# A graph network's attention layer: run sums as one accumulated product a block, square roots by Heron's steps on VectorE

## The chip, the cores and the metric

One core of one Trainium2 chip runs the whole program in a single launch. The metric is the device time of one execution in microseconds (us). The kernel before takes 4303.54 us, the median of three runs (4303.48 to 4307.41).

## What is computed

Four graph layers run one after the other on N = 3125 nodes with D = 128 features and E = 103125 edges, which are sorted by their target `dst`, about 33 to a target. Only layer 0, an attention layer with H = 8 heads, is touched:

```
q_dst = Q[dst] + rel_q[edge_type]
k_src = K[src] + rel_k[edge_type] + (time_emb @ Wt + bt)
euclid = sum(q_dst * k_src, -1) / sqrt(DH) * decay
man_dist = norm(m[src] - m[dst])
logits = alpha * euclid - (1 - alpha) * hyp_beta * man_dist * decay
seg_max = segment_max(logits, dst);  ex = exp(logits - seg_max[dst])
agg = segment_sum(v_src * ex / segment_sum(ex, dst)[dst], dst)
```

Then follow a projection, two layer norms and a feed-forward part, and layers 1 to 3.

## The kernel before, in words

**Tiles and blocks.** The sorted edges are cut into 808 tiles of 128 (`TT`), one edge to a partition, and these into 101 blocks of `TPB` = 8 tiles (`NBLK`). A "run" is a stretch of edges of one target within a tile. Layer 0 computes sums, denominators and maxima of each run first and joins runs that cross tiles afterwards.

**The engines.** Nothing is scheduled by a tool: each engine has its own hand-written program (`pool_l0_windows`, `dve_l0_windows`, `act_l0_windows`, `pe_l0_windows`, `sp_l0_windows`), and semaphores tie them together. Iteration n of each loop works on four blocks at once: n (decay network, window of target rows), n-1 (products, squares, logits), n-2 (run maxima, exponentials, comparison) and n-3 (messages, run sums).

**GpSimd** (`pool_l0_windows`, L1218) gathers the source rows of block n, one indirect DMA for each tile (L1200), into a ring of four blocks. Before the seventh gather it raises the eight squared distances of block n-2 to the power 0.5 (`pool_w_distances`, L1238), and before the first it waits until the messages of block n-4 are formed (`gs_used`).

**VectorE** (`dve_l0_windows`) forms the messages of block n-3 (L1870), adds, subtracts and multiplies the gathered rows against TensorE's products in PSUM (`dve_w_scores`, L1880, L1882, L1884, once for each half block), does the decay product and two scans for the run maxima (L1916 to L1922), compares the targets of edges within a tile (`dve_same_half`, L1854, once for each half), sums over the head's columns (L1931), takes the low part of the window (L1890), waits for the distances and ends with the logits (L1938 to L1940).

**TensorE** (`pe_l0_windows`) makes the attribute product and the picks of target rows for each half block (`pe_w_products`, L2451 and L2459), turns the logits into rows (L2479), spreads the target numbers (`pe_same_half`, L2420), sums the runs (`pe_sums`, L2443 and L2444: for each pair of tiles two products of 128 edges by 136 columns into one bank, four times a block, alternating two banks), runs the decay network (L2486, L2508), and in `pe_keep_busy` (L2434) multiplies three times into a bank nobody reads:

```python
def pe_keep_busy(e, k):
    e.wait_ge(g.addend_used, 2 * k + 2)
    for _ in range(3):
        e.matmul(bank[0][:, :], ident[:, :], Wt4[:, :], start=True, stop=True)
```

**ScalarE** squares the differences (L1394), makes the pick matrices (L1411, L1418), takes the exponentials and copies each pair of sums out of PSUM (`act_sums`, L1380, four times a block). **SyncE** stores 1024 rows a block to `y_rows` (`sp_store_sums`, L921): the comparison matrix has a row for each edge, so each edge's row holds the sum of its run and any edge of the run can be read back.

**Positions.** Beside the loop, `dve_positions` counts for each node where its edges end: 25 blocks with two operations over the 808 tiles (L1823, L1824), then 25 blocks with a gather of 128 keys on GpSimd and two operations on them (L1830, L1831). The starts of the nodes are the ends of their predecessors: `sp_positions` writes the ends to memory in node order and reads them back shifted by one (L967, L971, L972), between the loop's own loads on the same queue. After the loop `pool_join` gathers each node's last row from `y_rows`, and `sp_join` reads the last edge of each tile.

Of the kernel before, what the change touches and what calls it, by code (L numbers as in the profile page):

```python
# [15 lines left out]
P = 128  # L16
# [8 lines left out]
TPB = 8  # L25
# [28 lines left out]
WIN = P - NET  # L54

# [77 lines left out]
class Signals:  # L133


    def __init__(self, sem):
# [143 lines left out]
        self.d_out = sem("d_out")  # L280

# [112 lines left out]
def program(nc, a, out):  # L394
    ctx = ExitStack()
    with ctx:
# [22 lines left out]
        y_rows = {L: dram(f"y_rows{L}", [EW, W_Y[L]]) for L in (0, 1, 3)}  # L419
        c_rows = {L: dram(f"carry_rows{L}", [TT, W_Y[L]]) for L in (0, 1, 3)}  # L420
# [81 lines left out]
        tlog = [c_.take(4 * P, TPB * H).rearrange("p (t f) -> p t f", t=4) for _ in range(2)]  # L502
        RING_IX = 3
# [30 lines left out]
        tile_ix = sb("tile_ix", [P, NB], I32)  # L534
        npos = sb("npos", [P, 8, NB])
# [23 lines left out]
        half_row = weights0[:, 8 * D + NBLK:8 * D + NBLK + TPB]  # L559
# [401 lines left out]
        def sp_positions(e, near):  # L961
            e.dma_start(first_pos[near], row_bc(first_last[0, 0:TT])).then_inc(g.d_pos, 16)
            e.dma_start(last_row, row_bc(first_last[1, 0:TT])).then_inc(g.d_pos, 16)
            for _ in range(2 * NB + 2):
                yield
# [9 lines left out]
        def sp_l0_windows(e):  # L975
# [11 lines left out]
            for n in range(NBLK + 3):  # L987
# [7 lines left out]
                if 0 <= n - 1 < NBLK:  # L995
                    sp_load_runs(e, n - 1, H, 0)
                    sp_load_keys(e, n - 1, dst_hl, 0)
                if n >= 3:
                    sp_store_sums(e, 0, n - 3, 0)

        def sp_l0_any(e):
# [21 lines left out]
            for _ in sp_positions(e, False):  # L1023
                pass

        def sp_join(e, L, j, phase, layers):
            YE, CE, LR = rows_of(L)
# [3 lines left out]
            lasts = y_rows[L].rearrange("(t e) w -> t e w", e=P)[:, P - 1, :]  # L1031
            e.dma_start(LR[:, 0:TC - 1, :], lasts[0:(TC - 1) * P, :].rearrange("(c p) w -> p c w", p=P)).then_inc(g.d_ends, 16)
            e.dma_start(LR[0:REST, TC - 1, :], lasts[(TC - 1) * P:TT, :]).then_inc(g.d_ends, 16)
            e.wait_ge(g.join_back, 6 * (j + 1) if L != 3 else 14)
# [183 lines left out]
        def pool_l0_windows(e):  # L1218
            positions = pool_positions(e, True)
            for n in range(NBLK + 3):  # L1220
                next(positions, None)
                if n < NBLK:
                    if n >= RING:
                        e.wait_ge(g.gs_used, n - RING + 1)
                        e.wait_ge(g.dist_ready, n - RING + 1)
# [4 lines left out]
                elif n - 2 < NBLK:  # L1230
                    pool_w_distances(e, n - 2)

        def pool_w_distances(e, k):
            d2 = small[k % 2][:, 1, 0:TPB]
            if k == 0:
                e.wait_ge(g.l0_prep, 2)
            e.wait_ge(g.squares, 2 * k + 2)
            e.tensor_tensor(d2, d2, half_row, ALU.pow).then_inc(g.dist_ready, 1)  # L1238

        def pool_l0_any(e):  # L1240
# [9 lines left out]
            for _ in pool_positions(e, False):  # L1250
                pass

        def pool_join(e, L, j, phase, layers):
            YE, CE, _ = rows_of(L)
# [3 lines left out]
            for b in range(NB):  # L1258
                pool_gather(e, YE[:, b, :], y_rows[L], end_ix[:, b:b + 1], g.d_nodeg)
# [111 lines left out]
        SUM_BANKS, SUM_BANKS_W = (5, 7), (1, 7)  # L1371
# [47 lines left out]

        def act_l0_windows(e):  # L1420
# [5 lines left out]
            for n in range(NBLK + 3):  # L1426
# [11 lines left out]
                if b3:  # L1438
                    act_sums(e, i3, D + H, 0, 0, y_stored(i3, 0), SUM_BANKS_W)
# [8 lines left out]
                if b3:  # L1448
                    act_sums(e, i3, D + H, 1, 0, y_stored(i3, 0), SUM_BANKS_W)
                if b1:  # L1450
                    act_w_squares(e, i1, 1)
                if b2:
                    e.wait_ge(g.max_cols, i2 + 1)
                    if i2 >= 2:
                        e.wait_ge(g.sums_pe, 4 * (i2 - 1))
                        e.wait_ge(g.d_y[s2], 16 * (i2 // 2))
                    e.activation(msg[s2][:, :, D:D + H], v3(bank[6][:, 2 * P:2 * P + R]), ACT.Copy).then_inc(g.exp_ready, 1)
                    e.activation(ybuf[s2][:, :, D + H:D + 2 * H], v3(bank[6][:, P:P + R]), ACT.Copy).then_inc(g.max_copied, 1)
                if b3:
                    act_sums(e, i3, D + H, 2, 0, y_stored(i3, 0), SUM_BANKS_W)  # L1460
# [2429 lines left out]
```

## Time and profile before

| | |
|---|---|
| median of 3 runs | 4303.54 us |
| profiled execution, own time | 4303.84 us |
| its span, first to last instruction | 4302.1 us |
| mean granted TensorE clock | 0.891 of 2.4 GHz |
| busy: PE, DVE, ACT, POOL | 78%, 75%, 48%, 52% of the span |
| layer 0's loop | about 166 to 1534 us of the span |
| chain of waits, shares of the span | PE 33%, DVE 24%, POOL 21% |

In the profile PE is TensorE, PEld its weight loads, DVE VectorE, ACT ScalarE, POOL GpSimd and SPq the queue of SyncE. A row of a timeline has start and duration in us, engine, line, operation, output<-inputs, shapes and count, and in brackets the idle time before it and what ended it. A timeline's durations overlap a little where operations follow each other, so what an operation takes from its engine is read as the distance to the next one's start. The TensorE clock is granted at one of two levels, 1.0 (2.4 GHz) and 0.5 (1.2 GHz); a mean lies between.

### The profile page before, as it was taken

Reading aid. Unit: us, or ns where it says so; the run is one execution under the profiler, and the core shown is the slowest. Engines: PE = TensorE matmul, PEld = TensorE weight load, DVE = VectorE, ACT = ScalarE, POOL = GpSimd, SP = SyncE. Lnnn points to the kernel's source line nnn. Section 1 sums busy time; section 2 is a strip of 40 time slices with the busy share of each in tenths; the row PEclk is TensorE's granted clock in tenths of the full one; section 3 lists DMA queues with packets and bytes.
Section 4 is the critical chain, followed back from the end, with each engine's and each line's share of the span. In section 5 each row is a group of like instructions: output and inputs, shape, how many; then the busy total and the mean of one; then the engine's idle time right before and its main releaser. Section 6 shows DMA issues by size and latency. Waiting matters only on the chain.

```text
span 4302.1 us, 86569 instructions
## 1 busy us (share of the span) xinstructions
PE 3349.1 (78%) x31445; PEld 2746.6 (64%) x31445; DVE 3220.5 (75%) x6328; ACT 2083.6 (48%) x6017; POOL 2220.2 (52%) x2554
## 2 busy tenths in 40 slices
PE   1389889879999936177856788857899999779995
PEld 1155555545555524177745678744899999679995
DVE  5488877767777734799957887767666666779997
ACT  2366655546666613499944576730322222234443
POOL 0277788858888750088822200000455555458883
PEclk7699999989999968588877899978999999989998
DMA  4677777778888720100002211123344444223331
GB/s 89 212 208 216 211 207 209 206 162 232 229 228 229 216 67 1 42 13 14 13 10 95 80 40 48 40 100 117 114 129 124 127 122 128 85 68 128 127 128 66
DMA packets 387384, 524.58 MB, mean 122 GB/s; under 512 B 85571, under 2 KB 315269, under 8 KB 386815
## 3 DMA queue, kind: packets, MB, share of 16 engines
q1 hardware_dynamic: 332799, 354.60, 27.8%
q0 software_dynamic: 54144, 164.25, 14.2%
q8 instruction: 258, 4.23, 0.4%
q14 instruction: 183, 1.50, 0.1%
HBM read 407.61 MB, written 111.07 MB: 121 GB/s over the span
## 4 chain that ended last, share of the span: by engine, by line
PE 33%; DVE 24%; POOL 21%; issue 11%; ACT 5%; DMA 4%; SPq 2%; DVEq 0%; POOLq 0%; ACTq 0%
POOL arena_a L1200 16%; PE psum L3726 5%; POOL arena_c L1238 4%; PE psum L3742 4%; PE psum L3677 4%; PE psum L3675 4%; PE psum L3642 2%; PE psum L3701 2%; PE psum L3724 2%; PE psum L3314 2%; DVE arena_a L3222 2%; PE psum L3673 2%; DVE arena_c L3215 1%; DVE msg_parts L3464 1%; DVE Hn L3192 1%
## 5 line engine op out<-in xcount | busy, mean ns | idle before, releaser
L1200 POOL DMA_INDIRECT arena_a<-src_table,src_tix x808 | 832.2, 1030 | 429.6 <-issue 387.8
L3446 POOL TENSOR_SCALAR node_hot<-arena_c 128x128 fp32r<-128x128 f32 x575 | 365.4, 646 | 903.3 <-DVE arena_c L3334 566.8
L3464 DVE SCALAR_TENSOR_TENSOR msg_parts<-psum,msg_parts 128x512 fp32r<-128x512 f32 (+2 forms) x644 | 425.6, 661 | 259.4 <-ACT msg_parts L3613 226.4
L3164 POOL TENSOR_SCALAR node_hot_dst<-arena_c 128x128 fp32r<-128x128 f32 x587 | 382.2, 667 | 123.9 <-DVE arena_c L3568 67.9
L3613 ACT ACTIVATE msg_parts<-psum 128x512 fp32r<-128x512 f32 (+2 forms) x325 | 186.2, 573 | 520.6 <-PE psum L3677 520.6
L3675 PE MATMUL psum<-arena_c,arena_a 128*128 128x128 bf16 x3675 | 406.4, 220 | 0.0
L3677 PE MATMUL psum<-arena_c,arena_a 128*128 128x128 bf16 x3675 | 406.4, 220 | 0.0
L1394 ACT ACTIVATE arena_a<-arena_a 128x128 f32<-128x128 f32 x808 | 239.2, 297 | 195.5 <-DVE arena_a L1882 195.3
L3673 PE MATMUL psum<-src_tix,arena_a 128*128 128x128 bf16 x1225 | 272.4, 222 | 71.0 <-DVE arena_a L3350 37.2
L3042 PE MATMUL psum<-arena_a,arena_c 128*128 128x150 f32 x1800 | 291.3, 329 | 39.9 <-ACT arena_c L2984 39.7
L3628 ACT ACTIVATE msg_parts<-psum 128x512 fp32r<-128x512 f32 (+1 forms) x319 | 185.2, 581 | 260.4 <-PE psum L3726 260.4
L3042 PEld LDWEIGHTS psum<-arena_a,arena_c 128*128 128x128 f32 x1800 | 280.5, 222 | 45.1 <-ACT arena_c L2984 43.8
L3726 PE MATMUL psum<-arena_c,arena_a 128*128 128x128 bf16 x3675 | 308.9, 219 | 0.0
L2434 PE MATMUL psum<-weights,ident 128*128 128x512 f32 x606 | 279.1, 597 | 0.1
L3314 PE MATMUL psum<-arena_a,arena_c 128*128 128x129 f32 x1250 | 201.1, 307 | 84.9 <-DVE arena_c L3215 84.8
L2981 ACT ACTIVATE arena_c<-arena_c,arena_b 128x128 f32<-128x128 f32 x850 | 251.1, 386 | 28.5 <-DVE arena_b L2895 28.5
L3675 PEld LDWEIGHTS psum<-arena_c,arena_a 128*128 128x128 bf16 x3675 | 258.1, 98 | 0.0
L1380 ACT ACTIVATE arena_c<-psum 128x272 f32<-128x272 f32 x404 | 157.5, 390 | 207.8 <-PE psum L2444 201.8
L3726 PEld LDWEIGHTS psum<-arena_c,arena_a 128*128 128x128 bf16 x3675 | 258.0, 98 | 0.0
L2443 PE MATMUL psum<-arena_c 128*128 128x136 f32 x808 | 186.8, 314 | 91.1 <-DVE arena_c L1870 91.0
L3677 PEld LDWEIGHTS psum<-arena_c,arena_a 128*128 128x128 bf16 x3675 | 257.7, 98 | 0.0
L2443 PEld LDWEIGHTS psum<-arena_c 128*128 128x128 f32 x808 | 135.7, 198 | 183.3 <-DVE arena_c L1870 111.4
(599 smaller groups left out, 10095.6 us busy)
## 6 DMA issues: line engine op xcount, KB each, us to landing
y_rows<-arena_c SPq DMA_DIRECT2D x101, 576.0 KB, 4.2
arena_a<-bucket_rows SPq DMA_DIRECT2D x150, 384.0 KB
arena_b<-near_keys SPq DMA_DIRECT2D x101, 252.0 KB
arena_a<-bucket_rows SPq DMA_DIRECT2D x50, 448.0 KB
arena_a<-bucket_lists SPq DMA_DIRECT2D x25, 896.0 KB
pair_counts<-arena_c SPq DMA_DIRECT2D x25, 800.0 KB
arena_a<-bucket_lists SPq DMA_DIRECT2D x25, 704.0 KB
arena_a<-src_table,src_tix POOLq DMA_INDIRECT x808
```

The costliest lines, as they stand in the source:

```text
L1200: e.indirect_dma_start(out_, None, table, bass.IndirectOffsetOnAxis(ap=idx, axis=0)).then_inc(sem, 16)
L2434: e.matmul(bank[0][:, :], ident[:, :], Wt4[:, :], start=True, stop=True)
L2443: e.matmul(bank[bk][:, 0:w], same[s][:, t, :], msg[s][:, t, 0:w], start=True, stop=True)
L3042: put = e.matmul(bank[2 + s][:, 0:3 * KT], hot_pos[s][:, j, :], routed_v[s][:, j, :, :].rearrange("p f k -> p (f k)"), start=(j == 0), sto ...
L3164: return e.tensor_scalar(node_hot3[at % RING_H][:, i, :], iota_row, dst_lo[:, b, t:t + 1], None, ALU.is_equal)
L3314: put = e.matmul(bank[6 + b % 2][:, 0:D + 1], expd[b % 2][:, k, :], H1[:, k, :], start=(k == 0), stop=(k == NB - 1))
L3446: return e.tensor_scalar(node_hot[at % RING_M][:, i, :], iota_row, src_lo[:, b, 2 * k + j:2 * k + j + 1], None, ALU.is_equal)
L3464: e.scalar_tensor_tensor(out=to[:, 1, 0:nt, :], in0=bank[at % 4][:, 0:nt * P].rearrange("p (t f) -> p t f", f=P), scalar=0.0, in1=to[:, 0, ...
L3673: e.matmul(to, attr_rows[s][:, c_], Wc12, start=True, stop=False)
L3675: e.matmul(to, row_hot[0][s][:, c_], A3[:, part, sb_ * D:(sb_ + 1) * D], start=False, stop=False)
L3677: put = e.matmul(to, row_hot[1][s][:, c_], B3[:, part, b * D:(b + 1) * D], start=False, stop=(part == 2))
L3726: put = e.matmul(to, src_rows3[s][:, c_], A3[:, part, k * D:(k + 1) * D], start=False, stop=(part == 2))
```

## The change

Eight edits, all in layer 0:

1. **Run sums.** The comparison matrix of a block no longer has a row for each edge but 112 rows (`RES`) numbered by the target modulo 112, 8 rows for runs that began in an earlier tile, and 8 rows for the last run of each tile. TensorE sums all eight tiles of a block into one bank (`pe_run_sums`, 8 products of 144 columns, accumulated), ScalarE copies once (`act_run_sums`), and SyncE stores 120 rows to `run_sums` and 8 to `last_sums` (`sp_store_runs`). `pe_same_half`, its key loads, `pe_sums` and `act_sums` leave the loop.
2. **Comparison.** `dve_run_rows` compares the row number of each edge with the numbers 0 to 127 held in PSUM, in two operations after the second half's scores, where `dve_same_half` stood in two places. The row numbers of all edges are formed once before the loop (`dve_run_columns`, on 808 columns, with four products of TensorE).
3. **Maxima.** ScalarE copies the maxima to `max_w`; VectorE multiplies them by a mask of first edges ahead of the messages.
4. **Square roots.** GpSimd's power goes. VectorE guesses the root by halving the bits and does two Heron steps, eight columns wide, ahead of the logits.
5. **`pe_keep_busy`** goes with the rest of the order in `pe_l0_windows`.
6. **Positions.** The ends are shifted by one node with a product (a rotated identity) and two copies, and the three DMAs of `sp_positions` go. Eleven small operations more compute `run_ix`.
7. **After the loop** the gathers of the nodes' rows read `run_sums` by `run_ix`, and the tile ends come from `last_sums`.
8. **The test** that chooses this path asks for targets of a block within 111 of its first, before within 125.

```diff
-                        if t == 3 * TPB // 4 and n >= 2:
-                            pool_w_distances(e, n - 2)
                         pool_gather(e, GS[n % RING][:, t, :], src0, ...
...
+            e.tensor_tensor(msg_w[s][:, :, D + H:D + 2 * H], v3(max_w[s]), bc(first_col[...], 2, H), ALU.mult)
...
+        def dve_run_rows(e, k):
+            e.tensor_tensor(same[s][:, :, 0:RES_ALL], bc(row_col[:, at], 2, RES_ALL), bc(row_no_p[:, 0:RES_ALL], 1, TPB), ALU.is_equal)
+            e.tensor_tensor(same[s][:, :, RES_ALL:P], bc(last_col[:, at], 2, TPB), bc(row_no_p[:, RES_ALL:P], 1, TPB), ALU.is_equal).then_inc(g.same_ready, 2)
...
-                    dve_same_half(e, i2, 0, dst_col, 0)
                 if b1:
                     dve_w_scores(e, i1, 1)
                 if b2:
-                    dve_same_half(e, i2, 1, dst_col, 0)
+                    dve_run_rows(e, i2)
...
+                    own.step(e.tensor_scalar(guess.bitcast(I32), d2.bitcast(I32), 0.5, ROOT_BITS, ALU.mult, ALU.add))
+                    own.mark(e.reciprocal(other, guess))
                 if b0:
                     dve_w_low(e, i0)
                 if b1:
-                    e.wait_ge(g.dist_ready, i1 + 1)
+                    own.settle()
+                    own.mark(e.tensor_tensor(other, other, d2, ALU.mult))
+                    own.mark(e.tensor_tensor(v3(eu), v3(eu), bc(hrow[:, 1, :], 1, TPB), ALU.mult))
+                    own.settle()
+                    own.step(e.tensor_tensor(guess, guess, other, ALU.add))
+                    own.step(e.reciprocal(other, guess))
+                    own.step(e.tensor_tensor(other, other, d2, ALU.mult))
+                    own.step(e.scalar_tensor_tensor(out=guess, in0=guess, scalar=0.25 * ROOT_TRIM ** 2, in1=other, op0=ALU.mult, op1=ALU.add))
...
+        def pe_run_sums(e, k):
+            s = k % 2
+            e.wait_ge(g.gs_used, k + 1)
+            e.wait_ge(g.same_ready, 2 * (k + 1))
+            if k:
+                e.wait_ge(g.sums_out, 4 * k)
+            for t in range(TPB):
+                rows = e.matmul(bank[SUM_BANKS_W[s]][:, 0:WMAX], same[s][:, t, :], msg_w[s][:, t, :], start=(t == 0), stop=(t == TPB - 1))
+            rows.then_inc(g.sums_pe, 4)
...
-                    pe_sums(e, i3, D + H, 0, 0, SUM_BANKS_W)
+                    pe_run_sums(e, i3)
...
-                if b1:
-                    pe_keep_busy(e, i1)
```

TensorE's rows of one block before, from the logits turned into rows (L2479) to the next block's first attribute product (L2451). The sums L2443 and L2444 stand in four places:

```order
L2479 MATMUL psum<-ident,arena_c 64x128
L2443 MATMUL psum<-arena_c 128x136
L2444 MATMUL psum<-arena_c 128x136
L2486 MATMUL psum<-arena_c,arena_b 128x512
L2420 MATMUL psum<-arena_c,hilo_w 128x512
L2451 MATMUL psum<-weights,arena_c 128x512
L2459 MATMUL psum<-win_parts_52,pick_w_49 128x256 x8
L2443 MATMUL psum<-arena_c 128x136
L2444 MATMUL psum<-arena_c 128x136
L2495 MATMUL psum<-ident,arena_c 128x64
L2496 MATMUL psum<-ident,arena_c 128x64
L2420 MATMUL psum<-arena_c,hilo_w 128x512
```

The same place with the change (L2596 is the turn, L2571 the run sums, L2602 the decay network's first layer, L2553 and L2561 attributes and picks, L2607 and L2608 the turns back, L2613 the second layer):

```order
L2596 MATMUL psum<-ident,arena_c 64x128
L2571 MATMUL psum<-arena_c 128x144 x8
L2602 MATMUL psum<-arena_c,arena_b 128x512
L2553 MATMUL psum<-weights,arena_c 128x512
L2561 MATMUL psum<-win_parts_53,pick_w_50 128x256 x8
L2607 MATMUL psum<-ident,arena_c 128x64
L2608 MATMUL psum<-ident,arena_c 128x64
L2613 MATMUL psum<-arena_b 64x128 x4
```

All eight sums now stand ahead of the second half's attribute product and picks, where two stood, and the rows L2434 x3 that followed the last L2420 are gone.

VectorE's rows at the end of a block before, from the second half's last product (L1884) to the next block's messages (L1870):

```order
L1884 TENSOR_TENSOR arena_a<-arena_a,psum 128x4x128
L1854 TENSOR_TENSOR arena_c<-psum,dst_col 128x512
L1931 TENSOR_REDUCE arena_c<-arena_a 128x64
L1890 TENSOR_TENSOR win_parts_52<-arena_b,win_parts_52 128x256
L1938 TENSOR_TENSOR arena_c<-arena_c,hrow 128x64
L1939 TENSOR_TENSOR arena_c<-arena_c,hrow 128x64
L1940 TENSOR_TENSOR arena_c<-arena_c 128x64
```

With the change (from L1977, the same product, to L1926, the masked maxima ahead of the messages):

```order
L1936 TENSOR_TENSOR arena_c<-arena_c,psum 128x8x120
L1937 TENSOR_TENSOR arena_c<-arena_c,psum 128x8x8
L2029 TENSOR_REDUCE arena_c<-arena_a 128x64
L2032 TENSOR_SCALAR arena_c<-arena_c 128x8
L2033 RECIPROCAL arena_c<-arena_c 128x8
L1983 TENSOR_TENSOR win_parts_53<-arena_b,win_parts_53 128x256
L2038 TENSOR_TENSOR arena_c<-arena_c 128x8
L2039 TENSOR_TENSOR arena_c<-arena_c,hrow 128x64
L2041 TENSOR_TENSOR arena_c<-arena_c 128x8
L2042 RECIPROCAL arena_c<-arena_c 128x8
L2043 TENSOR_TENSOR arena_c<-arena_c 128x8
L2044 SCALAR_TENSOR_TENSOR arena_c<-arena_c 128x8
```

Behind them stand L2047, L2048 and L1926, three operations of 128x64. Seven operations of 128x8 are new.

## Rows read from the trace of the kernel before

**Rows 1.** Late blocks: us; busy PE, PEld, DVE, ACT, POOL; clock, DMA share, GB/s
```profile
1105.10:1495.40 390.30, 364.29 (x1795) 231.97 (x1793) 306.26 (x608) 259.16 (x928) 315.50 (x289) 1.00 0.81 228
```

**Rows 2.** GpSimd's power L1238, one a block, in three stretches: first and last start
```profile
L1238 POOL TENSOR_TENSOR arena_c<-arena_c,weights x24: 1661/1858/1912, 221.9 to 521.5; 128x8 f32<-128x8 f32 x24
...
L1238 POOL TENSOR_TENSOR arena_c<-arena_c,weights x24: 1666/1675/1686, 549.8 to 868.5; 128x8 f32<-128x8 f32 x24
...
L1238 POOL TENSOR_TENSOR arena_c<-arena_c,weights x33: 1666/1676/1685, 1105.1 to 1495.4; 128x8 f32<-128x8 f32 x33
```

**Rows 3.** Waits, 1105.1 to 1495.4: us in total, times, longest us
```profile
DVE arena_c L1938 <- POOL arena_c L1238: 78.2, 32, 2.6
```

**Rows 4.** Timeline of VectorE over one early block
```profile
406.90 0.22 DVE L1940 TENSOR_TENSOR arena_c<-arena_c 128x64 f32<-128x64 f32 x1
407.05 0.63 DVE L1823 TENSOR_SCALAR arena_b<-dst_tix,node_id 128x808 f32<-128x808 f32 x1
...
408.74 1.23 DVE L1870 TENSOR_TENSOR arena_c<-arena_a,arena_c 128x1024 f32<-128x1024 f32 x1
409.88 0.68 DVE L1880 TENSOR_TENSOR arena_a<-arena_a,psum 128x512 f32<-128x512 f32 x1
...
413.30 0.68 DVE L1854 TENSOR_TENSOR arena_c<-psum,dst_col 128x512 f32<-128x512 f32 x1
413.90 0.67 DVE L1880 TENSOR_TENSOR arena_a<-arena_a,psum 128x512 f32<-128x512 f32 x1
414.50 0.67 DVE L1882 TENSOR_TENSOR arena_a<-arena_a,psum 128x512 f32<-128x512 f32 x1
```

**Rows 5.** Timeline of VectorE, two small chained operations
```profile
933.99 0.18 DVE L1840 TENSOR_SCALAR npos<-npos 128x25 f32<-128x25 f32 x1
934.20 0.18 DVE L1841 TENSOR_SCALAR npos<-npos 128x25 f32<-128x25 f32 x1
```

**Rows 6.** Groups by form, whole span: VectorE's smallest reciprocals
```profile
L3200 DVE RECIPROCAL dst_tix<-dst_tix 128x1 f32<-128x1 f32 x25 | 4.1, 164 | 0.9
...
L1639 DVE RECIPROCAL stat<-stat 128x25 f32<-128x25 f32 x7 | 2.2, 314 | 0.2
```

**Rows 7.** Timeline of TensorE, a block with half clock
```profile
332.39 0.50 PE L2443 MATMUL psum<-arena_c 128*128 128x136 f32 x2 [1.70 <-DVE arena_c L1870]
...
334.65 2.62 PE L2459 MATMUL psum<-win_parts,pick_w 128*128 128x256 f32 x8
```

**Rows 8.** Timeline of TensorE, a block at full clock
```profile
650.71 0.50 PE L2443 MATMUL psum<-arena_c 128*128 128x136 f32 x2 [0.71 <-DVE arena_c L1870]
...
652.59 1.40 PE L2459 MATMUL psum<-win_parts,pick_w 128*128 128x256 f32 x8
...
655.09 0.50 PE L2443 MATMUL psum<-arena_c 128*128 128x136 f32 x2
...
655.66 2.74 PE L2434 MATMUL psum<-weights,ident 128*128 128x512 f32 x6
```

**Rows 9.** Timeline of TensorE, the block after, half clock for longer
```profile
664.76 0.82 PE L2443 MATMUL psum<-arena_c 128*128 128x136 f32 x2 [1.33 <-DVE arena_c L1870]
...
668.02 2.69 PE L2459 MATMUL psum<-win_parts_last,pick_w_last 128*128 128x256 f32 x8
```

**Rows 10.** Busy time and clock, one us inside the block of rows 7
```profile
334.00:335.00 1.00, 1.00 (x3) 0.40 (x2) 0.97 (x4) 1.00 (x7) 0.81 (x1) 0.50 1.02 270
```

**Rows 11.** Timeline of GpSimd where the positions are written and read back
```profile
918.81 1.67 POOL L1238 TENSOR_TENSOR arena_c<-arena_c,weights 128x8 f32<-128x8 f32 x1 [13.38 <-ACT arena_a L1394]
...
937.00 0.95 POOL L1200 DMA_INDIRECT arena_a<-src_table,src_tix  x1 [14.06 <-DVE arena_c L1870]
```

**Rows 12.** Timeline of SyncE's queue at the same place
```profile
902.30 29.97 SPq L972 DMA_DIRECT2D npos<-end_pos  x1
```

**Rows 13.** Timeline of VectorE at the loop's start
```profile
191.51 0.42 DVE L1890 TENSOR_TENSOR win_parts<-arena_b,win_parts 128x256 fp32r<-128x256 f32 x1 [15.41 <-ACT win_parts L1403]
```

**Rows 14.** DMA issues of the page: count, size, us to landing
```profile
y_rows<-arena_c SPq DMA_DIRECT2D x101, 576.0 KB, 4.2
```

More of the change, by code:

```diff
@@ L963, in sp_positions @@
             e.dma_start(last_row, row_bc(first_last[1, 0:TT])).then_inc(g.d_pos, 16)
+            if near:
+                return
             for _ in range(2 * NB + 2):
@@ L1838, in dve_positions @@
             e.wait_ge(g.d_pos, 80)
+            if near:
+                e.wait_ge(g.pos_ends, 1)
+                own.mark(e.tensor_copy(start[:, 1:NB], bank[2][:, 1:NB]))
+                own.step(e.tensor_copy(start[:, 0:1], bank[2][:, 0:1]))
+                own.mark(e.tensor_copy(start[0:1, 1:NB], bank[2][0:1, 0:NB - 1]))
+                own.step(e.memset(start[0:1, 0:1], 0.0))
             own.step(e.tensor_tensor(degree, end, start, ALU.subtract))
@@ L1895, in dve_l0_windows @@
             e.tensor_tensor(minus_place, minus_place, iota_col, ALU.subtract)
-            e.memset(half_row, 0.5)
             e.memset(wd2_wide, 0.0)
+            e.memset(shift_w[:, 0:1], 0.0)
+            e.tensor_copy(shift_w[:, 1:P], ident[:, 0:P - 1])
+            e.tensor_scalar(final_w, ones[:, :], ident[:, P - 1:P], None, ALU.mult)
+            own.mark(e.tensor_scalar(no_edge, ident[:, 0:1], -5.0, None, ALU.mult))
             e.memset(wd1_2, 0.0).then_inc(g.l0_prep, 1)
+            dve_run_columns(e, own)
             positions = dve_positions(e, own, True)
@@ L2428, in pe_pick @@
             e.matmul(bank[2][:, :], win_w[:, :], hlt[s][:, hf * 512:(hf + 1) * 512], start=True, stop=True).then_inc(g.picks_pe, 1)
-        def pe_keep_busy(e, k):
-            e.wait_ge(g.addend_used, 2 * k + 2)
-            for _ in range(3):
-                e.matmul(bank[0][:, :], ident[:, :], Wt4[:, :], start=True, stop=True)
         def pe_sums(e, k, w, pair, layers, banks=SUM_BANKS):
@@ L2464, in pe_l0_windows @@
             rows_ = bank[3][0:R, 0:P]
+            e.wait_ge(g.l0_prep, 2)
+            for i, (lo, hi) in enumerate(((0, HALF), (HALF, TT))):
+                e.matmul(bank[1 + 6 * i][:, 0:hi - lo], shift_w, dst_col[:, lo:hi], start=True, stop=True)
+                columns = e.matmul(bank[2 + 4 * i][:, 0:hi - lo], final_w, dst_col[:, lo:hi], start=True, stop=True)
+            columns.then_inc(g.keys_read, 2 * NBLK)
             e.wait_ge(g.d_dec, 192)
@@ L2509, in pe_l0_windows @@
                     d_.then_inc(g.decay_pe, 1)
+                if n == 2 * NB + 1:
+                    e.wait_ge(g.pos_ends, 1)
+                    e.matmul(bank[2][:, 0:NB], keys_pos[True][1], end, start=True, stop=True).then_inc(g.d_pos, 48)
         def pe_max_cols(e, k, nh, layers, rows_in):
```

167 lines of the change are left out of this document (119 added, 48 removed).

## The prediction

> **What bounds the loop now.** I read the page first: only layer 0's loop is touched, a third of the span, and the chain of waits gives GpSimd 21% of the span, nearly all of it here. Then I set the length of a block beside what each engine does in it. GpSimd's power L1238 runs once a block, so the distance of its starts is the block's length [rows 2]. Early, (521.5 - 221.9) / 23 = 13.03 us (stage A, the 25 blocks in which the positions cost VectorE two wide operations); then (868.5 - 549.8) / 23 = 13.86 us (stage B, 25 blocks with a ninth gather on GpSimd); late, (1495.4 - 1105.1) / 32 = 12.20 us (stage C, the other 51).
>
> In stage C TensorE shows 93% busy, VectorE 78%, GpSimd 81% [rows 1], and none of these shares says who sets the pace. The waits do: VectorE waits for the power 78.2 / 32 = 2.44 us in each block [rows 3], and it waits for little else. GpSimd, for its part, is never short of work there: eight gathers and the power fill the 12.2 us. So **GpSimd sets the pace**, VectorE has 12.20 - 2.44 = 9.76 us of its own, and TensorE is padded: three of its products (L2434, 2.74 us in [rows 8]) feed nothing.
>
> **GpSimd after the change.** It loses the power, 1.68 us [rows 2], and comes to 12.20 - 1.68 = 10.5 us a block at most, 1.3 more in stage B for the ninth gather. It would be bound only if VectorE stayed under that.
>
> **VectorE after the change.** What an operation takes from it is the distance to the next start.
> - Out: two comparisons, 413.90 - 413.30 = 0.60 each [rows 4]: -1.20.
> - In: the comparison with row numbers, 960 and 64 columns. The messages' 1024 columns take 409.88 - 408.74 = 1.14 [rows 4]; a second operation adds about the 0.15 that a small one takes when nobody waits on it (407.05 - 406.90) [rows 4]: +1.30.
> - In: the masked maxima, 64 columns: +0.15.
> - In: seven operations of eight columns. No row has this form. A chained one of 25 columns takes 0.21 [rows 5], reciprocals last 0.16 with one column and 0.31 with 25 [rows 6]. Five at 0.2, mostly chained, and two reciprocals near 0.2: +1.40. The bounds are 7 x 0.15 = 1.05 and 7 x 0.31 = 2.2.
>
> Together 9.76 - 1.20 + 1.30 + 0.15 + 1.40 = **11.4 us**. The order rows show no idle place for it: all of it stands between two messages. So VectorE takes over as the bound, and most of the 2.44 us that it stops waiting is eaten by its own new work.
>
> **TensorE's chain inside the block.** The eight sums stand now between the messages and the second half's picks, and VectorE needs these picks for L1882 of the second half. It gets there 414.50 - (408.74 + 1.23) - 0.60 = 3.93 us after the messages end [rows 4], the comparison in between having left. TensorE took 652.59 + 1.40 - 650.71 = 3.28 us from its first sum to the last pick [rows 8], with one pair of sums in it (655.66 - 655.09 = 0.57 a pair). Now eight sums of 144 columns stand there: L2434 streams 3 x 512 columns in 2.74 us [rows 8], hence 2.05 for 1152. 3.28 - 0.57 + 2.05, less 0.25 (my estimate for L2420, which goes), is 4.5: VectorE waits some 0.5 us. At full clock a block takes **11.9 us**.
>
> **The granted clock.** This decides the sign. Late in the loop it stays at 1.00 [rows 1]; there TensorE is padded. Where it once had nothing to do for 1.70 us while waiting for the messages, with only the short turn of the logits before, half clock (0.50, 1.2 GHz) followed [rows 7, 10], and the stretch from L2443 to the last pick took 334.65 + 2.62 - 332.39 = 4.88 us against 3.28 at full clock [rows 7, 8]: +1.60 us. In another block it took 668.02 + 2.69 - 664.76 = 5.95 us [rows 9]: +2.67. At 650.71 the idle time was 0.71 and the clock held [rows 8]. The change takes 2.74 us of filler and both L2420 out of every block, and it makes TensorE wait at two places: for the messages, at the end of VectorE's longer tail, and for the window's low part (L1890, now L1983), which VectorE reaches only after the comparison and the reduction. Both waits come out near 2 us, longer than the 1.70 that was enough. And the slow stretch that follows holds exactly the sums and picks on which VectorE now waits, with no slack left. I take 1.60 us in every block of stages A and B, and in half the blocks of stage C.
>
> The Trainium skill ("TensorE: Matmul & The Clock Gate", section "HAM oscillation — how this bites in real kernels") ties the fall to one long idle gap, longer than either of my two; by it the clock would hold and the time be that of the first rival below. Its section on a second failure mode says that short idles between groups of products, if frequent, are enough. The row with 1.70 us agrees with the second, so I side with that.
>
> **The sum**, against the profiled execution's 4303.84 us (0.30 over the median).
> - Stage A: 11.9 + 1.69 for the two wide operations (408.74 - 407.05 [rows 4]) + 1.6 = 15.2 against 13.03: +2.2 x 25 = +54.
> - Stage B: 11.9 + 0.5 (two 128-column operations, an estimate from the 0.15 and 0.68 of [rows 4]) + 1.6 = 14.0 against 13.86: +4.
> - Stage C: 11.9 + 0.8 = 12.7 against 12.20: +0.5 x 51 = +26.
> - The shift of the positions through memory goes. Its read-back holds SyncE's queue for 29.97 us [rows 12], the loop's loads behind it come late, and GpSimd idles 13.38 and 14.06 us [rows 11]: -27.
> - Before the loop, some 15 operations on 808 columns at 1.69 / 2 = 0.85 us: 13 us, under the 15.41 us in which VectorE waits for the first window [rows 13]: 0. Were the cover gone, +13.
> - The row index, 13 small operations at 0.21: +3.
> - After the loop, one copy instead of four and a store of 72 KB instead of 576 KB, which took 4.2 us to land [rows 14]: -4. For the 101 stores themselves I book nothing: the DMA share is 0.81 [rows 1], and nobody waited for them.
>
> +54 + 4 + 26 - 27 + 3 - 4 = +56: **4360 us**, about 1.3% slower. No change is what a measurement of this kernel cannot tell from zero, 0.2% or 9 us.
>
> **Rivals.**
> - *The clock holds.* For it: late in the loop it never fell, and the new waits are two shorter ones, not one. Against: rows 7. Then A is 13.6 (+0.57 x 25 = +14), B 12.4 (-1.46 x 25 = -36), C 11.9 (-0.3 x 51 = -15), and -28 for the rest: -65, **4239 us**. It decides if TensorE's idle stretches stay without consequence. Chance 0.25.
> - *The clock falls only in stage A*, where VectorE's tail is longest: -65 + 25 x 1.6 = -25, **4279 us**. Chance 0.13.
> - *It falls in each block and for as long as in rows 9*: -65 + 101 x 2.67 = +205, **4509 us**. Against: a slow TensorE is busy nearly all the time, which in both rows brought the clock back. Chance 0.07.
> - *The change does not do what it says*: the stricter test of 111 rows sends the program down the general path, several operations more a block. A block has 1024 / 33 = 31 targets, so hardly. Chance 0.02, slower by far.
>
> My forecast has 0.53. Its own spread comes from the small operations, 101 x -0.35 = -35 to 101 x +0.8 = +80, and from stage C, no fall to a fall in each block, -41 to +41.
>
> **How the numbers follow.** Faster by over 9 us: the first two rivals, less what of the second reaches zero, 0.32 in all. Slower: the forecast, the third and the last, less the forecast's lower edge, 0.61. Within 9 us: 0.07. The range reaches down past the clock-holds case by part of the low bound of the small operations, 4215, and up to the forecast plus 80, 4440; 4509 and what lies under 4215 are left out.
>
> **What would show it.** Right: L1238's successor on VectorE costs about 1.4 us a block; the messages L1927 start every 12 to 13 us late in the loop, about 15 early; GpSimd idles at its first gather waiting for them; TensorE's clock in the late stretch lies well under 1.00, and VectorE waits at L1975 for L2561. No 28 us hole near the 54th block. Wrong: a clock of 1.00 there with blocks under 12 us; small operations far from 0.2 us; or VectorE waiting for gathers, which would make GpSimd the bound still.

## The result, and the profile after

The changed kernel takes **4415.91 us** (median of 4 runs, 4412.47 to 4417.18), the kernel before beside it 4305.48 us (4303.48 to 4309.65): ratio 1.0254, 95% interval 1.0236 to 1.0272. It is slower by 2.5%, where 1.3% was forecast, and lies inside the range. Profiled execution against profiled execution the difference is 4415.44 - 4303.84 = +111.6 us; the sum said +56.

The starts of the messages (VectorE, L1870 before, L1927 after, 101 of them) give the length of a block in each stage. Before, the 1st, 26th, 51st and 101st start at 226.0, 552.7, 895.9 and 1523.6 us; after, at the bounds of these windows.

Windows of the changed kernel, one for each stage A, B, C: us; busy PE, PEld, DVE, ACT, POOL; clock, DMA share, GB/s:

```profile
224.60:607.70 383.10, 264.44 (x1200) 197.13 (x1200) 310.58 (x727) 169.84 (x650) 192.90 (x203) 0.77 0.53 148
607.70:959.30 351.60, 258.89 (x1203) 194.54 (x1202) 283.39 (x727) 169.84 (x650) 211.12 (x222) 0.82 0.59 166
959.30:1637.00 677.70, 541.12 (x2352) 416.41 (x2352) 537.00 (x1355) 325.58 (x1266) 355.39 (x376) 0.76 0.56 157
```

| stage | blocks | before, us | after, us | difference | block after | forecast |
|---|---|---|---|---|---|---|
| A | 25 | 326.7 | 383.1 | +56.4 | 15.32 | 15.2 |
| B | 25 | 343.2 | 351.6 | +8.4 | 14.06 | 14.0 |
| C | 50 | 627.6 | 677.7 | +50.1 | 13.55 | 12.7 |

The means of stage C hide two things at its ends. At its start, where the positions were read back, the first two distances between messages are 39.61 and 13.35 us before and 17.61 and 13.33 after; the last three, where the loop runs out, add up to 25.7 us before and 33.1 after. The 45 distances between have a mean of 12.20 us before and 13.64 after.

So stages A and B came out as forecast, and stage C did not. Its clock is 0.76, where it was 0.97 before (1.00 in the late blocks of [rows 1]), and TensorE's busy 541 us are no sign of more work: many of its products run at half the rate.

Waits of the changed kernel, 1100 to 1350 us (some 18 blocks): us in total, times, longest:

```profile
POOL arena_a L1233 <- DVE arena_c L1927: 75.0, 19, 4.3
DVE arena_a L1973 <- PE psum L2553: 41.3, 18, 2.3
...
PE psum L2561 <- DVE win_parts L1983: 23.7, 12, 2.0
...
PE psum L2561 <- DVE win_parts_last L1983: 11.8, 6, 2.0
PE psum L2571 <- DVE arena_c L1927: 11.0, 19, 0.8
```

The wait of VectorE for the power, 2.44 us a block [rows 3], is gone, and one of 41.3 / 18 = 2.3 us for TensorE stands in its place. GpSimd now waits 75.0 / 19 = 3.9 us a block for the messages. TensorE has two idle places a block, the row of L2561 standing here under two buffer names: (23.7 + 11.8) / 18 = 1.97 us ahead of the picks L2561, and 0.6 us ahead of the sums L2571.

What TensorE does between them, two blocks of its timeline (start, us, row):

```profile
1110.82 2.07 PE L2561 MATMUL psum<-win_parts,pick_w 128*128 128x256 f32 x8 [1.99 <-DVE win_parts L1983]
1112.69 0.41 PE L2596 MATMUL psum<-ident,arena_c 128*64 128x128 f32 x1
1113.66 4.17 PE L2571 MATMUL psum<-arena_c 128*128 128x144 f32 x16 [0.56 <-DVE arena_c L1927]
...
1118.09 1.13 PE L2553 MATMUL psum<-weights,arena_c 128*128 128x512 f32 x2
1118.65 1.51 PE L2561 MATMUL psum<-win_parts,pick_w 128*128 128x256 f32 x8
...
1124.46 2.07 PE L2561 MATMUL psum<-win_parts,pick_w 128*128 128x256 f32 x8 [1.97 <-DVE win_parts L1983]
...
1127.53 4.07 PE L2571 MATMUL psum<-arena_c 128*128 128x144 f32 x16 [0.78 <-DVE arena_c L1927]
```

The granted clock of two stretches of this block, as windows:

```profile
1111.00:1117.00 6.00, 5.45 (x23) 5.01 (x24) 5.71 (x16) 2.15 (x10) 2.36 (x3) 0.50 0.64 165
1118.00:1124.00 6.00, 4.49 (x23) 2.73 (x22) 4.46 (x8) 4.01 (x16) 4.52 (x5) 1.00 0.61 174
```

It is 0.50 from the picks behind the idle place to the end of the sums, and 1.00 behind them. L2561 runs twice a block. Behind the busy stretch its eight picks take 1.51 us, behind the idle place 2.07. The eight sums L2571 then take 4.06 to 4.19 us; the runs below show 2.23 for the same sums at full clock. The second half's attribute product L2553 stands behind them, and for it VectorE waits.

The roots on VectorE, timeline of one late block:

```profile
1301.20 0.16 DVE L2032 TENSOR_SCALAR arena_c<-arena_c 128x8 int32<-128x8 int32 x1
...
1302.13 0.17 DVE L2041 TENSOR_TENSOR arena_c<-arena_c 128x8 f32<-128x8 f32 x1
1302.33 0.20 DVE L2042 RECIPROCAL arena_c<-arena_c 128x8 f32<-128x8 f32 x1
1302.77 0.17 DVE L2044 SCALAR_TENSOR_TENSOR arena_c<-arena_c 128x8 f32<-128x8 f32 x1
1302.97 0.22 DVE L2047 SCALAR_TENSOR_TENSOR arena_c<-arena_c,hrow 128x64 f32<-128x64 f32 x1
```

Each takes its engine some 0.2 us. From L2032 to L2047 behind them pass 1302.97 - 1301.20 = 1.77 us, of which L1983 has 0.29 and L2039 0.25: 1.23 for the seven, a little less than the 1.40 of the forecast.

### The profile page after: what moved, and what is told of

It is laid out like the page before. It is cut to its first block, busy times and chain, and to the rows that moved or that the text cites. A ratio compares the mean times of both kernels' runs of the same rounds, so it can differ in the third digit from the quotient of the medians.

```text
span 4413.7 us, 84542 instructions
## 1 busy us (share of the span) xinstructions
PE 3247.9 (74%) x30647; PEld 2809.2 (64%) x30647; DVE 3355.8 (76%) x7174; ACT 1955.3 (44%) x5714; POOL 1987.5 (45%) x2454
## 3 DMA queue, kind: packets, MB, share of 16 engines
q0 software_dynamic: 54144, 164.25, 13.4%
q14 instruction: 185, 1.51, 0.1%
## 4 chain that ended last, share of the span: by engine, by line
PE 46%; DVE 39%; issue 5%; ACT 5%; DMA 2%; SPq 2%; POOL 1%; DVEq 0%; POOLq 0%; ACTq 0%
PE psum L2571 9%; PE psum L3834 5%; PE psum L3850 4%; PE psum L3785 4%; PE psum L3783 4%; DVE arena_c L1927 3%; DVE arena_c L2029 3%; PE psum L2553 3%; DVE arena_c L1936 2%; PE psum L3750 2%; PE psum L2561 2%; PE psum L3809 2%; PE psum L3832 2%; PE psum L3422 2%; DVE arena_a L1975 2%
## 5 line engine op out<-in xcount | busy, mean ns | idle before, releaser
L1233 POOL DMA_INDIRECT arena_a<-src_table,src_tix x808 | 771.5, 955 | 627.9 <-DVE arena_c L1927 410.0
L2571 PE MATMUL psum<-arena_c 128*128 128x144 f32 x1616 | 405.8, 442 | 134.4 <-DVE arena_c L1927 134.4
L2571 PEld LDWEIGHTS psum<-arena_c 128*128 128x128 f32 x1616 | 377.0, 324 | 167.7 <-DVE arena_c L1927 167.7
L1424 ACT ACTIVATE arena_a<-arena_a 128x128 f32<-128x128 f32 x808 | 239.7, 297 | 544.8 <-DVE arena_a L1975 544.8
L2561 PE MATMUL psum<-win_parts,pick_w 128*128 128x256 f32 x1088 | 219.9, 354 | 133.8 <-DVE win_parts L1983 133.7
L2561 PEld LDWEIGHTS psum<-win_parts,pick_w 128*128 128x128 f32 x1088 | 173.6, 228 | 224.7 <-DVE win_parts L1983 189.1
L1973 DVE TENSOR_TENSOR arena_a<-arena_a,psum 128x512 f32<-128x512 f32 x202 | 138.1, 684 | 231.0 <-PE psum L2553 230.9
L3089 ACT ACTIVATE arena_c<-arena_c,arena_b 128x128 f32<-128x128 f32 x850 | 251.2, 387 | 28.6 <-DVE arena_b L3003 28.6
L3783 PEld LDWEIGHTS psum<-arena_c,arena_a 128*128 128x128 bf16 x3675 | 257.9, 98 | 0.0
L3834 PEld LDWEIGHTS psum<-arena_c,arena_a 128*128 128x128 bf16 x3675 | 257.9, 98 | 0.0
```

The costliest lines, as they stand in the source:

```text
L1233: e.indirect_dma_start(out_, None, table, bass.IndirectOffsetOnAxis(ap=idx, axis=0)).then_inc(sem, 16)
L2561: rows = e.matmul(picked[:, t, :], pick_w[s][:, 4 * hf + t, :], win_parts[s][:, part, :], start=(part == 0), stop=(part == 1))
L2571: rows = e.matmul(bank[SUM_BANKS_W[s]][:, 0:WMAX], same[s][:, t, :], msg_w[s][:, t, :], start=(t == 0), stop=(t == TPB - 1))
L3783: e.matmul(to, row_hot[0][s][:, c_], A3[:, part, sb_ * D:(sb_ + 1) * D], start=False, stop=False)
L3834: put = e.matmul(to, src_rows3[s][:, c_], A3[:, part, k * D:(k + 1) * D], start=False, stop=(part == 2))
```

## The experiments

**The theory:** without the filler, the three unread products of `pe_keep_busy`, TensorE stands idle often enough for its clock to fall in every block, and because the sums are ordered ahead of the second half's picks, the slow stretch lies on VectorE's path. **Rivals:** VectorE's added operations are the cost; the roots are; the order of TensorE is, at any clock. Eleven kernels were run. Where nothing else is said, an edit is made to the changed kernel. A difference between two runs is taken by their ratios to the kernel before, times 4303.5 us.

**Filler back, three products (e1).**

```diff
+                if b1:
+                    pe_keep_busy(e, i1)
                 if b0:
                     e.wait_ge(g.hid_act, i0 + 1)
```

> The changed kernel with the three unread TensorE products a block put back where they stood. Clock theory: they keep TensorE's clock up, the wait of VectorE for the second half's attribute product (2.3 us a block late in the loop) shrinks to about 0.5 us, messages start every 11.9 us late in the loop, and the time falls by about 160 us to 4230 to 4280 us, below the kernel before. Rival, that VectorE's new operations and the order of the sums set the pace and the clock is a side effect: within 20 us of 4416 us, or longer by what the products add to TensorE (2.7 us a block).

Measured: 4244.76 us, ratio to the kernel before 0.9874 (0.9858 to 0.9891): 1.0254 - 0.9874, or 164 us less than the changed kernel, by adding products that nobody reads. Windows, 1100 to 1350 us, first of the changed kernel, then of this run:

```profile
1100.00:1350.00 250.00, 204.03 (x881) 157.59 (x881) 197.81 (x494) 123.58 (x476) 139.18 (x148) 0.75 0.59 167
```

```profile
1100.00:1350.00 250.00, 229.16 (x1154) 151.63 (x1155) 231.01 (x576) 150.49 (x558) 161.89 (x171) 1.00 0.69 195
```

Clock 1.00 instead of 0.75, and the 20 groups of eight sums seen whole between 1100 and 1340 us all take 2.23 us. Blocks are 14.06, 12.37 and 11.70 us in A, B and C. This is the forecast's first rival nearly to the number: 13.6, 12.4, 11.9, and 4239 us. VectorE's remaining wait for TensorE:

```profile
DVE arena_a L1973 <- PE psum L2558: 7.8, 21, 0.7
DVE arena_a L1975 <- PE psum L2566: 3.8, 20, 0.2
```

0.37 and 0.19 us a block, where 0.5 was forecast for full clock. So VectorE's added work costs about what was booked for it, and the rest of the change gains 1.3% if the clock holds. Only the filler was changed here, so the 164 us are its absence, and the wait at L1973 shrinks by 2.29 - 0.37 = 1.92 us for a block that is 1.85 us shorter. In stage A even three products do not hold the clock throughout: it is 0.94 there, and 9 of 25 groups of sums take 3.6 to 4.2 us. The blocks without a slow group last 13.4 us there.

**One product instead of three (e2).** The same edit with `range(1)`.

> The same with one unread product a block instead of three. Clock theory: some blocks keep full clock and some do not, so a time between e1_filler3 and 4416 us, about 4340 us, with a mean granted clock in the late loop between 0.75 and 1. If the clock were no matter: 4416 us.

Measured: 4359.03 us, 1.0142 (1.0125 to 1.0159). Window, and the sums of late blocks, one of them left out:

```profile
1100.00:1350.00 250.00, 205.05 (x989) 140.17 (x989) 213.33 (x534) 138.63 (x519) 150.36 (x159) 0.92 0.64 180
```

```profile
1136.86 3.89 PE L2576 MATMUL psum<-arena_c 128*128 128x144 f32 x16 [0.95 <-DVE arena_c L1927]
...
1162.14 2.23 PE L2576 MATMUL psum<-arena_c 128*128 128x144 f32 x16 [0.95 <-DVE arena_c L1927]
1173.84 2.23 PE L2576 MATMUL psum<-arena_c 128*128 128x144 f32 x16 [0.95 <-DVE arena_c L1927]
1185.54 3.62 PE L2576 MATMUL psum<-arena_c 128*128 128x144 f32 x16 [0.95 <-DVE arena_c L1927]
1198.87 3.78 PE L2576 MATMUL psum<-arena_c 128*128 128x144 f32 x16 [0.95 <-DVE arena_c L1927]
1212.19 3.90 PE L2576 MATMUL psum<-arena_c 128*128 128x144 f32 x16 [0.95 <-DVE arena_c L1927]
```

Between 1100 and 1340 us the sums took 2.23 us in nine blocks and 3.6 to 4.2 in nine. The distance to the next block shows the price at once: 11.7 us behind 2.23, 13.3 behind 3.6 and 3.8. A third of the dose leaves half of the blocks slow. By the ratios it is 48 us less than the changed kernel and 115 more than e1, so the time lies between the two, as expected.

**The kernel before without its filler (e3).** The one edit is made to the kernel before:

```diff
-                if b1:
-                    pe_keep_busy(e, i1)
```

> The kernel before without its three unread products a block. If taking them out is by itself what slows TensorE: the clock falls in most blocks here too. GpSimd's pace of 12.2 us leaves VectorE 2.4 us, though, so the price is hidden in part: 4305 to 4350 us. If the fall needs the change's longer VectorE tail as well: clock near 1 late in the loop and 4305 us.

Measured: 4307.70 us, 1.0020 (1.0011 to 1.0030). Window and, from the waits, the one for the power, 1100 to 1350 us:

```profile
1100.00:1350.00 250.00, 207.59 (x1032) 139.72 (x1031) 198.97 (x393) 162.25 (x595) 202.04 (x185) 0.88 0.82 230
```

```profile
DVE arena_c L1938 <- POOL arena_c L1238: 37.3, 20, 2.6
```

The clock falls here too, in about every second block, from 1.00 to 0.88 in the mean, and costs 9 us in all. VectorE's wait for the power shrinks from 2.44 us [rows 3] to 37.3 / 20 = 1.87: GpSimd's pace hides the slow stretch. By the starts of the messages stage A is 9.5 us longer than before, B 1.8 longer and C 1.8 shorter: late in the loop nothing was lost. The same edit costs 164 us once that cover is gone. From this run alone the filler would look nearly useless.

**Filler back, roots back on GpSimd (e6).** To e1: `pool_w_distances` returns ahead of the seventh gather, and the seven operations go.

```diff
+                        if t == 3 * TPB // 4 and n >= 2:
+                            pool_w_distances(e, n - 2)
...
-                    own.step(e.tensor_scalar(guess.bitcast(I32), d2.bitcast(I32), 0.5, ROOT_BITS, ALU.mult, ALU.add))
...
+                    e.wait_ge(g.dist_ready, i1 + 1)
```

> e1_filler3 with the square root back on GpSimd (one power a block) and without the seven small VectorE operations. GpSimd theory: its pace of about 12.2 us a block returns, 13.8 us where it also gathers keys, so about 4270 us, 25 us over e1_filler3. If VectorE's small operations cost as much as GpSimd's power did: equal to e1_filler3 within 10 us.

**Roots back, no filler (e8).** The same edit to the changed kernel.

> The changed kernel (no filler, sums in one place ahead of the picks) with the square root back on GpSimd. If the clock's fall needs only the missing filler and the place of the sums: still falling in most blocks late in the loop, but VectorE has 1.4 us less of its own and 2.4 us of wait for GpSimd to hide in, so 12.2 to 12.6 us a block and 4290 to 4330 us. If VectorE's longer tail is what makes it fall: clock near 1 late in the loop, 4270 us.

Measured: 4291.64 us, 0.9971 (0.9960 to 0.9982) and 4326.83 us, 1.0049 (1.0033 to 1.0066). Together with the runs above, as ratios to the kernel before:

| | filler x3 | no filler |
|---|---|---|
| kernel before | 1 | 1.0020 |
| changed, power on GpSimd (e6, e8) | 0.9971 | 1.0049 |
| changed, roots on VectorE (e1; the change) | 0.9874 | 1.0254 |

With the filler the roots on VectorE gain 0.97%, some 42 us, where 25 were expected; without it they cost 2.05%, some 88 us. Over the whole kernel the sign of this edit goes with the clock. By the starts of the messages, from e6 to e1, A grows from 334.7 to 351.4 us, B shrinks from 345.6 to 309.2 and C from 605.4 to 584.9: the gain comes from the stages in which GpSimd set the pace. e8 also shows what stage C was forecast to do. Its sums:

```profile
1142.31 3.57 PE L2574 MATMUL psum<-arena_c 128*128 128x144 f32 x16 [0.95 <-DVE arena_c L1939]
1154.60 2.23 PE L2574 MATMUL psum<-arena_c 128*128 128x144 f32 x16 [0.81 <-DVE arena_c L1939]
1166.90 3.88 PE L2574 MATMUL psum<-arena_c 128*128 128x144 f32 x16 [0.83 <-DVE arena_c L1939]
1179.15 2.23 PE L2574 MATMUL psum<-arena_c 128*128 128x144 f32 x16 [0.69 <-DVE arena_c L1939]
```

Of 19 blocks between 1100 and 1340 us 11 are slow, mostly every second one, and the clock is 0.88. Behind these sums of 3.57 and 3.88 us the next block still comes 12.3 us later, since GpSimd sets the distance; behind the five groups of 4.21 us in this stretch it comes 13.1 to 13.5 us later, so GpSimd's pace covers only part of a slow stretch. In the changed kernel all 17 groups seen whole in the same stretch took 4.06 to 4.19 us. "Half the blocks" was right for a kernel that GpSimd paces.

**Late sums (e4).** In TensorE's order the sums go behind the second half's picks.

```diff
-                if b3:
-                    pe_run_sums(e, i3)
...
                 if b1:
                     pe_w_products(e, i1, 1)
+                if b3:
+                    pe_run_sums(e, i3)
```

> The changed kernel with the eight run sums moved behind the second half's picks on TensorE, so that VectorE does not wait for what stands behind them; no filler. Order theory: VectorE's wait for the attribute product (2.3 us a block) goes, even at half clock, and blocks take 11.4 to 12 us: 4240 to 4290 us. If the clock alone matters wherever the sums stand: the waits move to another product and the time stays above 4380 us.

Measured: 4216.37 us, 0.9809 (0.9793 to 0.9825): 192 us less than the changed kernel, without a filler, and below the 4240 to 4290 expected. Window and wait:

```profile
1100.00:1350.00 250.00, 204.85 (x1057) 145.31 (x1056) 236.82 (x596) 150.26 (x575) 167.49 (x177) 0.90 0.70 200
```

```profile
PE psum L2553 <- DVE arena_a L1973: 27.1, 22, 1.2
```

The clock still falls (0.90), but the wait has turned round: TensorE waits for VectorE's L1973, and VectorE for TensorE hardly at all (1.3 us in 250). Part of the 192 us is also that the clock falls less, 0.90 against 0.75: two groups of sums in three take 2.12 us, the third 2.85. The slow ones are not free. ScalarE copies the sums ahead of the second half's squares L1424, and VectorE's first root operation needs these. From the timelines of ScalarE and VectorE in a slow block:

```profile
1120.99 0.29 ACT L1456 ACTIVATE arena_c<-psum 128x144 f32<-128x144 f32 x1 [2.98 <-PE psum L2571]
1122.48 0.17 DVE L2032 TENSOR_SCALAR arena_c<-arena_c 128x8 int32<-128x8 int32 x1 [0.58 <-ACT arena_a L1424]
```

The messages around it are 11.8 us apart, where others are 11.0.

**Both (e5).** Late sums and the three products.

> Run sums behind the second half's picks and three unread products a block: both repairs together. Clock theory, with VectorE's own 11.3 us a block as what is left: blocks of about 11.3 us late in the loop, clock near 1, 4190 to 4215 us, a little under e4_late_sums (4216). If TensorE, with 2.7 us of filler more, becomes the bound: above 4230 us.

Measured: 4165.41 us, **0.9672** (0.9656 to 0.9688), the fastest version, 3.3% under the kernel before, 5.7% under the changed one and below the 4190 to 4215 expected. Window:

```profile
1100.00:1350.00 250.00, 243.41 (x1225) 156.04 (x1224) 241.98 (x616) 154.74 (x587) 175.80 (x182) 1.00 0.71 205
```

With the filler the order is worth 87 us (e1 to e5): 1.18 us a block in A, 0.86 in B, 0.69 in C. With the late sums the filler is still worth 59 us (e4 to e5), so the order makes most of the fall harmless, not all of it. Late in the loop VectorE is the bound: it is busy 242 of 250 us and no wait of it has a row there, while TensorE, busy 243 us with its filler, waits for it. A block of 11.01 us is thus VectorE's own work, where 11.4 was forecast.

**Positions through memory again (e7).** To e1: the three DMAs of `sp_positions` return; the product and, on VectorE, three copies and a memset behind it go.

> e1_filler3 with the shift of the positions through memory put back (three DMAs on SyncE's queue) instead of the product. If the hole of the kernel before was the price of these transfers: 20 to 30 us over e1_filler3, about 4270 us, with GpSimd idle twice for over 10 us near the 54th block. If VectorE's new bound hides it: within 8 us.

Measured: 4262.83 us, 0.9897 (0.9879 to 0.9915), against e1's 0.9874 (0.9858 to 0.9891): 0.23% or 10 us, with intervals that overlap; the profiled spans differ by 4261.2 - 4247.1 = 14. GpSimd's wait around the place, 820 to 1000 us, first in e7, then in e1:

```profile
POOL arena_a L1231 <- DVE arena_c L1919: 51.1, 13, 24.0
```

```profile
POOL arena_a L1233 <- DVE arena_c L1927: 29.9, 12, 6.2
```

One wait of 24.0 us against one of 6.2: most of the hole is there with the DMAs and gone with the product. The two distances between messages at this place add up to 47.3 us in e7 and 29.3 in e1, which makes 18 us. The price of the DMAs in this kernel is between the 10 us of the ratios and these 18, short of the 20 to 30 expected.

**The idle place moved (e9, e10, e11).** VectorE takes the window's low part ahead of the comparison: e9 in the changed kernel, e10 with the late sums, e11 with late sums and filler.

```diff
                 if b1:
                     dve_w_scores(e, i1, 1)
+                if b0:
+                    dve_w_low(e, i0)
                 if b2:
                     dve_run_rows(e, i2)
...
                     own.mark(e.reciprocal(other, guess))
-                if b0:
-                    dve_w_low(e, i0)
```

> The changed kernel with one operation of VectorE moved: the window's low part (L1983) ahead of the comparison with row numbers instead of behind the reduction, 2.6 us earlier in a block. No filler, nothing added or left out. It asks which of TensorE's idle places makes the clock fall: in the changed kernel L2561 stands idle for 1.97 us in every block waiting for that part, is then seen at half clock (2.07 us for eight products, 1.51 after a busy stretch), and the eight sums behind it take 4.1 us against 2.23 at full clock. If that one idle place starts the fall, it goes, most blocks run their sums at full clock, and the time is 4250 to 4310. Rival: the idle time only moves to the wait for the messages (0.56 us now, then 2.5 or more), the clock falls there as often, the eight sums stay at 4.1 us, and the time is 4390 to 4420.

> The same move together with the sums behind the second half's picks, as in the run of the late sums (4216), still without filler. In that run the eight sums took 2.12 us in two blocks of three and 2.85 in the third, the granted clock was 0.90 late in the loop, and L2561 still waited 1.2 us on average for the low part. If that wait feeds the fall: clock 0.93 or more late in the loop and a time of 4180 to 4205. Rival, idle time moves elsewhere: 4210 to 4235, clock 0.90 as before.

> Late sums, filler of three products and the low part early. At a clock of 1.00 late in the loop VectorE was busy 97% of the time there, so it bounds the loop and the place of one of its operations should not matter: 4155 to 4180, as without the move (4165). Rival: the remaining waits of L2561 for the low part were on the path: 4140 or less.

Measured: e9 4432.19 us, 1.0271 (1.0254 to 1.0288); e10 4221.27 us, 0.9784 (0.9768 to 0.9801), not to be told from e4, clock 0.89; e11 4186.74 us, 0.9707 (0.9691 to 0.9724), 0.35% or 15 us slower than e5, with intervals that just do not overlap. No difference was expected, and this one was not followed. My theory that the 1.97 us ahead of L2561 were the trigger fell. The rival held in that the idle time only moved; it went ahead of L2596, though, and not ahead of the sums, and the time, 4432 us or 4420 by the ratio, is at or over the upper end of the 4390 to 4420 given. Timeline of e9:

```profile
1121.22 1.52 PE L2561 MATMUL psum<-win_parts,pick_w 128*128 128x256 f32 x8
1125.61 0.40 PE L2596 MATMUL psum<-ident,arena_c 128*64 128x128 f32 x1 [2.87 <-issue]
1126.84 4.21 PE L2571 MATMUL psum<-arena_c 128*128 128x144 f32 x16 [0.83 <-DVE arena_c L1927]
```

The picks run at once, in 1.52 us, and the idle time stands behind them, 2.87 us ahead of the logits' transpose L2596. The sums behind take 3.0 to 4.2 us. The mean clock rose from 0.75 to 0.84, because the picks are fast now, and the time did not fall: what a mean clock is worth depends on which products are slow. In this kernel the idle time moved, and the clock fell where it went.

## Why the prediction was right and wrong

**Right:**
- *The bound.* GpSimd set the pace late in the loop before; VectorE does now, with TensorE's slow stretch on its path.
- *VectorE's block at full clock*, forecast as 9.76 + 1.65 = 11.4 us of its own and 0.5 of waiting: e1's blocks are 11.70 in stage C and 12.37 in B (forecast 11.9 and 12.4). Its own work is 11.0 (e5), 0.4 less than forecast, its waits 0.37 + 0.19.
- *The sign, through the clock.* "Both waits come out near 2 us" was right in stage A (2.0 us ahead of the picks and 2.5 ahead of the sums on average). In stage C one of them is 1.97 us; the wait for the messages is only 0.6 to 0.8. The price of 1.60 us a slow block measured 15.3 - 13.4 = 1.9 in A, 14.06 - 12.37 = 1.69 in B, 13.64 - 11.70 = 1.94 in C (where neither end of the stage counts).
- *Stages A and B*: 15.32 and 14.06 against 15.2 and 14.0, together +65 for +58. In A this is in part luck: the block at full clock was put 0.2 too high (13.6 for 13.4) and the price of the slow stretch 0.3 too low.
- *The end of the loop*: from the last message to the first gather of the rows 10.4 us before, 5.9 after, 4.5 for the 4 booked.
- *The position shift, -27*: at its place the two distances add up to 39.61 + 13.35 = 52.96 us before, 28.6 over two blocks of 12.20, and to 30.94 after, 3.7 over two of 13.64. That is 25 us gained. In e1, where VectorE sets the pace, it is worth only 10 to 18 (e7).

**A case, not a rule:** "longer than the 1.70 that was enough" does not say when the clock falls. In stage A of the changed kernel:

```profile
329.87 1.21 PE L2561 MATMUL psum<-win_parts,pick_w 128*128 128x256 f32 x8 [2.15 <-DVE win_parts L1983]
...
334.42 4.21 PE L2571 MATMUL psum<-arena_c 128*128 128x144 f32 x16 [2.65 <-DVE arena_c L1927]
```

Behind 2.15 us of idle time the picks still run at a granted clock of 1.00, and it falls to 0.50 within the next idle place. The length of one idle place does not settle it.

**Wrong in size,** by 111.6 - 56 = 55.6 us, nearly all of it in one term:
- *"In half the blocks of stage C"* is the step that failed. The clock fell in practically every block there: 13.64 us against 12.7, 50 x 0.94 = 47 us. Of the 0.94 us, 0.8 are the other half of the blocks at the price booked and 0.34 the higher price (13.64 - 11.7 = 1.94), less 0.2 by which the block at full clock was put too high. I had kept from the kernel before that the clock stood at 1.00 late in the loop, although the filler, both L2420 and GpSimd's pace went with the change. e1 shows that the filler by itself holds the clock there. Without it, the clock is 0.88 where GpSimd sets the pace (e3 with L2420, e8 without) and 0.75 where it does not: e8 shows about half the blocks slow with the power on GpSimd, the changed kernel all of them. Why the clock comes and goes in the one and falls each time in the other no run here separates; the place of one idle stretch is not the reason (e9).
- The rest is small: A and B +7, the shift +2, and +3 for the last three distances of the loop, which shrink less than before and for which nothing was booked.

From outside the three stages came 111.6 - 114.9 = -3 us against -1, which was not followed. **Where VectorE waits** was forecast as L1975 for the picks. It is mainly L1973 for the attribute product L2553, which queues behind the same sums (41.3 us, against 3.4 at L1975). The mechanism stands, the place is one instruction earlier.

The Trainium skill ("TensorE: Matmul & The Clock Gate", section "HAM oscillation — how this bites in real kernels") describes one long idle gap and would have left the clock up. The traces decide against that reading here: blocks of 13.6 us with idle places of 1.97 and 0.6 us ran at a clock of 0.75. The same page of the Trainium skill tells in "A second HAM failure mode: psum-queue depth-cycling" of another kernel in which short idles between groups of products made the clock go up and down. The trace agrees with this one, as far as short idles go: 0.50 and 1.00 alternate within each block.

## What to carry to other kernels

Products that nobody reads may hold up the clock for products that somebody waits for: take them out last, and test their removal in the kernel as it will be, not in the one where another engine sets the pace and hides it (9 us there, 164 here). When an edit removes the bound, price the next engine at both clocks, and put the stretch that may run slow behind everything that another engine waits for: that order was worth 192 us without the filler and 87 with it. Read the loss at a stalled queue from the distances of the blocks beside it. The stage's whole length less its blocks at their usual length would give 18 us here for the 28.6 lost, because the last three distances of the loop are 10.9 us short.

## What the runs showed of the hardware that was not expected

- **A gather behind a power is slower.** On GpSimd in e6, timeline around one power:

```profile
1209.62 1.67 POOL L1274 TENSOR_TENSOR arena_c<-arena_c,weights 128x8 f32<-128x8 f32 x1
1211.47 1.02 POOL L1234 DMA_INDIRECT arena_a<-src_table,src_tix  x1 [0.18 <-issue]
1212.79 1.36 POOL L1234 DMA_INDIRECT arena_a<-src_table,src_tix  x1 [0.30 <-issue]
1214.46 0.95 POOL L1234 DMA_INDIRECT arena_a<-src_table,src_tix  x1 [0.30 <-issue]
1215.72 1.13 POOL L1234 DMA_INDIRECT arena_a<-src_table,src_tix  x1 [0.30 <-issue]
```

  The other gathers of the block take 0.95. The mean over 808 is 1034 ns in e6 and 963 in e1, so the power costs GpSimd its 1.67 us and 8 x 0.07 = 0.57 more a block. That may be part of why taking it away gained 42 us with the filler. Whether the power or the messages' traffic at that moment slows them was not tried.
- **The clock alternates with the blocks.** In e8 slow blocks come one to three in a row and in e2 one to four, with full-speed blocks between them, and the same instructions in each.
- **Half clock costs the sums nearly the whole factor:** 4.06 to 4.19 us against 2.23, a ratio of 1.82 to 1.88. Eight picks behind an idle place took 2.07 us at a clock of 0.50 and 1.21 at 1.00 (the row at 329.87), a ratio of 1.71; the 1.51 us behind a busy stretch are no fair measure, since they overlap with the product before.
